# A fused two-layer kernel: modulation rows in parts over earlier half slots, two last outputs reordered, the first norm's blocks in one run

**Profiler page.** One profiled execution on the slowest core, in us unless ns is written; L12 is line 12 of the kernel. 1 busy time (PEld: TensorE's weight loads), 2 busy tenths in 40 slices (PEclk: granted clock), 3 DMA queues, 4 the chain that ended last, 5 costly groups with the idle time before them and its releaser, 6 DMA issues. The chain is left out here.

```text
span 1201.5 us, 12997 instructions
## 1 busy us (share of the span) xinstructions
PE 1079.2 (90%) x4360; PEld 523.1 (44%) x4360; DVE 873.8 (73%) x1606; ACT 525.1 (44%) x1100; POOL 169.4 (14%) x143
## 2 busy tenths in 40 slices
PE   6678867689998999898899899999998999999997
PEld 3436633444443444344344344444444444444443
DVE  4887775566666788977779699678897587785654
ACT  3656554245543465436255354154435163531421
POOL 3100000011111322122121131222202000200100
PEclk9857768589999999899999899999999999999999
DMA  8511110413230234213220012013020011020000
GB/s 269 176 53 53 36 35 19 175 53 88 88 88 1 68 107 125 78 54 111 73 85 27 19 35 73 25 44 101 27 70 10 1 53 36 18 71 0 1 36 35
DMA packets 47570, 75.53 MB, mean 63 GB/s; under 512 B 8368, under 2 KB 16048, under 8 KB 47376
## 3 DMA queue, kind: packets, MB, share of 16 engines
q1 hardware_dynamic: 47216, 74.62, 19.7%
q0 software_dynamic: 288, 0.09, 0.2%
HBM read 66.16 MB, written 8.54 MB: 62 GB/s over the span
## 5 line engine op out<-in xcount | busy, mean ns | idle before, releaser
L1491 PE MATMUL g_g<-h,wt 128*128 128x512 f16 x1728 | 400.6, 380 | 5.7 <-DVE hid L1794 3.1
L1491 PEld LDWEIGHTS g_g<-h,wt 128*128 128x128 bf16 (+1 forms) x1728 | 167.9, 98 | 223.2 <-issue 33.8
L1505 PE MATMUL g_d<-wt,parts 128*128 128x512 bf16 (+1 forms) x864 | 206.2, 381 | 5.2 <-DVE tmp L1624 2.7
L2114 ACT ACTIVATE parts<-hid 128x512 f16<-128x512 f32 x108 | 68.0, 629 | 303.0 <-DVE hid L1794 303.0
L1414 PE MATMUL g_o<-shared 128*128 128x512 f32 x384 | 183.7, 622 | 14.4 <-DVE tmp L1585 6.4
L1787 DVE SCALAR_TENSOR_TENSOR hid<-th,g_g 128x512 f32<-128x512 f32 x108 | 73.5, 681 | 126.8 <-ACT th L2107 126.7
L1505 PEld LDWEIGHTS g_d<-wt,parts 128*128 128x128 f16 x864 | 83.9, 99 | 113.6 <-issue 16.5
L2224 POOL TENSOR_TENSOR acc<-acc,sqh 128x512 f32<-128x512 f32 x52 | 76.6, 1474 | 299.8 <-ACT sqh L2120 299.8
L1414 PEld LDWEIGHTS g_o<-shared 128*128 128x128 f32 x384 | 75.1, 199 | 99.0 <-issue 72.8
L1799 DVE TENSOR_TENSOR parts<-hid,parts 128x512 f16<-128x512 f32 x108 | 89.7, 831 | 26.0 <-ACT parts L2114 25.9
L2207 POOL TENSOR_TENSOR g_rstd<-g_var,g_power 128x4 f32<-128x4 f32 x20 | 24.2, 1211 | 339.8 <-DVE g_var L1531 339.8
(11 more groups left out here) (319 smaller groups left out, 1522.3 us busy)
## 6 DMA issues: line engine op xcount, KB each, us to landing
shared<-in_w SPq DMA_DIRECT2D x48, 256.0 KB, 2.7
x<-in_codes SPq DMA_DIRECT2D x32, 264.0 KB, 3.1
w_raw<-in_wt SPq DMA_DIRECT2D x16, 512.0 KB, 3.5
x<-in_wmod SPq DMA_DIRECT2D x7, 1024.0 KB, 5.2
wmod<-in_wmod SPq DMA_DIRECT2D x5, 1024.0 KB, 11.6
codes_f<-x SPq DMA_DIRECT2D x32, 132.0 KB, 1.7
gates<-in_x SPq DMA_DIRECT2D x4, 1024.0 KB, 8.6
x<-in_x SPq DMA_DIRECT2D x4, 1024.0 KB, 7.2
```

Source lines behind the costliest of these rows:

```text
L1491: mm = nc.tensor.matmul(pg[i][:], wide[:, k, o:o + P], h16[f % 2][:, s, k], start=(s == 0 and k == 0), stop=(s == 1 and k == KD - 1))
L1505: mm = nc.tensor.matmul(pd[j][:], parts16[:, t % 3, s, j * P:(j + 1) * P], wd[:, m, :], start=(m == 0 and s == 0), stop=(done and s == 1))
L2114: nc.scalar.activation(parts16[:, t % 3, 0], hid[:, t % 2], ACT.Copy).then_inc(hi_ready, 1)
```

**Starting point.**

- time, median of three runs: 1203.2 us
- span of the profiled execution: 1201.5 us
- busy over the span: PE 1079.2 us (90%), DVE 873.8 us (73%), ACT 525.1 us (44%), POOL 169.4 us (14%)
- granted TensorE clock, 60 to 100 us: 0.50
- granted TensorE clock, 160 to 180, 180 to 200, 200 to 220 us: 0.67, 0.87, 0.64
- granted TensorE clock, 260 to 300 us: 1.00
- one row product of a section (line 525): 0.59 us least and median, 1.06 us longest, 40 in all
- last instruction of the head; first product of the groups stage: 213.75 us; 215.61 us

**Task.**

```python
x = L0_attn_x                                             # (2, 1024, 512)
mod = (_silu(L0_c) @ L0_wmod).reshape(2, 6, 1, -1)        # six "sections"
sa, ca, ga, sb, cb, gb = (mod[:, i] for i in range(6))
...
h = _layernorm(x) * (1 + ca) + sa
x = x + ga * _L0_attn_ref(h, ...)                         # k, q, v, alpha; scan:
    # delta = k_t (v_t - k_t H);  H = a H + (1 - a) * surprise * delta;  y_t = q_t H
    # then rms norm of y, and a projection with Wo
h = _layernorm(x) * (1 + cb) + sb
x = x + gb * _L0_ffn_ref(h, ...)                          # ternary weights
... # the same frame for layer 1: a decaying scan with three projections,
    # and a feed-forward part with integer codes; its own six sections
```

**Modification.** The rows of sections 2, 3 and 4 are no longer eight products in a run at `h` = 27, 31 and 35. Each is cut into four quarters in consecutive half slots, with the transposes to columns in a fifth; the first quarter is at `h` = -7 and the last columns at `h` = 7. The third group's projection waits until these sections are out of the bank that they share. At the scan's end in the head, row 0's outputs come ahead of row 1's state. In the prefix, all four token blocks of the first norm run in a row before the scan's step, and the scan's fourth step leaves the prefix for the side work of the tiles.

```diff
--- before.py
+++ after.py
@@ -223,7 +223,7 @@
 
     HALVES = 2 * HC * R
     BEGIN = (-26, -18, 6, 16)
-    FROM, TERNARY_FROM = -28, -18
+    FROM, TERNARY_FROM, SECTIONS_FROM = -28, -18, -7
     STEPS = WSTEPS * PAIRS
 
     def stages(h):
@@ -248,7 +248,7 @@
 
     def late_section(h):
 
-        n, stage = divmod(h - BEGIN[3] - 11, 4)
+        n, stage = divmod(h - SECTIONS_FROM, KD + 1)
         return (n + 2, stage) if 0 <= n < EARLY_SECTIONS - 2 else (None, None)
 
     block = ctx.enter_context(nc.Block())
@@ -487,6 +487,8 @@
             if h == BEGIN[0] + KD:
                 log_decays()
             inputs(h)
+            if late_section(h)[1] == KD - 1:
+                section_row(late_section(h)[0])
             casts(h)
         act.wait_ge(ready, 2)
         for n in range(HC):
@@ -502,7 +504,7 @@
                         settled(n - 1, b)
                     if r == 3:
                         kept_state(n, b)
-                    if late_section(h)[1] == 0:
+                    if late_section(h)[1] == KD - 1:
                         section_row(late_section(h)[0])
                     casts(h)
         for b in range(B):
@@ -512,18 +514,20 @@
 
     @block.tensor
     def _(pe):
-        def section_row(n):
+        def section_row(n, ks=range(KD)):
             a, j = SECTIONS[n]
-            pe.wait_ge(wmod_in[n % MS], 16 * (n // MS + 1))
-            if n == 1:
-                pe.wait_ge(mod_kept, 1)
-            elif n == 2:
-                pe.wait_ge(kq_ready, 8)
-            elif n:
-                pe.wait_ge(mod_out, n)
-            for k in range(KD):
+            if 0 in ks:
+                pe.wait_ge(wmod_in[n % MS], 16 * (n // MS + 1))
+                if n == 1:
+                    pe.wait_ge(mod_kept, 1)
+                elif n == 2:
+                    pe.wait_ge(kq_ready, 2 * 2)
+                elif n:
+                    pe.wait_ge(mod_out, n)
+            for k in ks:
                 mm = nc.tensor.matmul(prow, csilu[:, a, k, :], wmod[:, n % MS, k, :], start=(k == 0), stop=(k == KD - 1))
-            mm.then_inc(mod_row, 1)
+            if KD - 1 in ks:
+                mm.then_inc(mod_row, 1)
 
         def section_columns(n):
             pe.wait_ge(mod_kept, n + 1)
@@ -549,6 +553,8 @@
             t.then_inc(t_full, 1)
 
         def projection(u, j, ks=range(KD)):
+            if u == 2 and j == 0:
+                pe.wait_ge(mod_out, EARLY_SECTIONS)
             for k in ks:
                 if j == 0:
                     pe.wait_ge(h_ready, u * KD + k + 1)
@@ -671,9 +677,17 @@
             nc.tensor.matmul(py[b], at_chunk(scan, "LT", t)[:, 2], w[b][:, (n * R + REFINE) % 2], start=True, stop=False)
             nc.tensor.matmul(py[b], at_chunk(scan, "kqT", t)[:, 2], state[b][:, n % 2], start=False, stop=True).then_inc(y_full[b], 1)
 
+        def sections(h):
+            n, stage = late_section(h)
+            if n and stage < KD:
+                section_row(n, (stage,))
+            elif n:
+                section_columns(n)
+
         for h in range(FROM, 0):
             means(h)
             inputs(h)
+            sections(h)
         pe.wait_ge(ready, 2)
         for n in range(HC):
             for r in range(R):
@@ -682,10 +696,7 @@
                     residual(n, r, b)
                     means(h)
                     inputs(h)
-                    if late_section(h)[1] == 0:
-                        section_row(late_section(h)[0])
-                    if late_section(h)[1] == 2:
-                        section_columns(late_section(h)[0])
+                    sections(h)
                     if r == 0 and n:
                         if b == 0:
                             states(n - 1, 1)
@@ -694,9 +705,9 @@
                             outputs(n - 1, 1)
                 if r == R - 1:
                     states(n, 0)
+        outputs(HC - 1, 0)
         states(HC - 1, 1)
-        for b in range(B):
-            outputs(HC - 1, b)
+        outputs(HC - 1, 1)
         pe.wait_ge(ok_ready, 1)
         nc.tensor.transpose(pm[0][0:1, 0:P], okp[:, 3:4], ident[:]).then_inc(ok_t, 1)
 
@@ -952,6 +963,8 @@
         def late(h):
             for i in share(h, STEPS):
                 ternary(*ternary_step(i))
+            if late_section(h)[1] == KD:
+                section(late_section(h)[0])
 
         for h in range(FROM, 0):
             if h == BEGIN[0] + 8:
@@ -971,9 +984,6 @@
                 weighted(n, r, 0)
                 inputs(h + 1)
                 late(h + 1)
-                for at in (h, h + 1):
-                    if late_section(at)[1] == 3:
-                        section(late_section(at)[0])
                 if r == R - 1:
                     changes(n, 0)
                     states(n, 0)
@@ -1221,10 +1231,10 @@
     MIXES = (((0, 0),), ((0, 1),), ((0, 2), (1, 0)), ((0, 3), (1, 1), (2, 0)), ((1, 2), (1, 3), (2, 1)), ((2, 2), (2, 3)))
     mix_no = {m: n for n, m in enumerate(sum(MIXES, ()))}
 
-    PREFIX, PREFIX_STEPS = 7, (-6, -5, -4, -2)
+    PREFIX, PREFIX_STEPS = 7, (-6, -5, -4)
     STEPS = HC * (R + 1)
     SECTION, SECTION_PERIOD = 3, 6
-    SETTLED_AT = 41
+    SETTLED_AT = 43
 
     def scan_step(q):
 
@@ -1874,12 +1884,12 @@
             if q == -7:
                 y_squares(0)
             if q == -5:
-                for j in range(2):
+                for j in range(NJ):
                     first_attention(j)
                     norm_stats(0, j)
+                norm_sums(("x", 0))
             if q == -4:
-                norm_sums(("x", 0))
-                first_maxima()
+                norm_rows(("x", 0))
             if q == -3:
                 for k in range(KD):
                     first_rows(k)
@@ -1887,15 +1897,9 @@
             if q == -6:
                 y_rows(0)
             if q == -5:
-                first_attention(2)
-                norm_stats(0, 2)
-            if q == -4:
-                norm_rows(("x", 0))
+                first_maxima()
             down_steps(q)
             scan_second(q)
-            if q == -5:
-                first_attention(3)
-                norm_stats(0, 3)
             if q == -2:
                 first_bounds()
```

**Effect.** The kernel now needs 1.3% less time.

The changed kernel takes 1188.1 us, the median of four runs (1186.5 to 1189.6), against 1203.5 us for the kernel before (four runs, 1203.2 to 1203.9). The ratio is 0.987, with a 95% interval of 0.9856 to 0.9883: 15.4 us faster, where 9 were forecast. The profiled execution was the slowest of the four, 1189.6 us, with a span of 1187.6 us; it is compared with the span of 1201.5 us before.

A forecast was written before the change was run, and what follows sets the result against it. The scan was taken to bound the kernel in the late half slots, with row products ahead of its residual products on PE. The terms, -12 + 3 + 4 - 1 - 3 = -9 us, gave 1194.2 us, range 1186.5 to 1201.5.

The forecast's parts named there:

- Late half slots: Late in the head, taking three row runs from ahead of the scan's residuals frees about 12 us, less 3 for clock.
- the gross: Late half slots: DVE's waits beside three rows, 15.4 us less three times 1.0, about 12 us freed.
- The clock's term: Late half slots: without the dense runs, residual and mask products run nearer the lower clock, costing 3 us.
- Early half slots: Where the rows move: twelve quarters at 1.2 to 2.1 us, clock raised by denser stream, 4 us of cost.
- the strongest way to the other side: Early half slots: PE's clock stays low, some 15 us exposed, ending about 1207 us; chance of over 0.2% slower 0.06.
- The head's end: At the scan's end in the head, row 0's outputs fill PE's 1.71 us wait for row 1, saving 1 us.
- The prefix: Before the tiles: norm ready about 3 us earlier, leaving scan step saves 1, costs about 1 in tiles; 3 us saved.
- the scan step that leaves: In the prefix: the step moved to the tiles' side work saves 1 us before the tiles.
- The 1 us in the tiles: In the tiles, where PE is full: the scan step moved there costs about 1 us of PE.

**Why the prediction was right in its direction and too small.**

**The outcome and its main cause.** The change was forecast to save 9 us, to 1194.2 us, with a range of 1186.5 to 1201.5; it measured 1188.1 us, 15.4 under before. The main cause is that three section rows, runs of eight matmuls of about 5 us each, stood in front of the scan's residual products late in the head, and now run in quarters of 1.0 to 1.9 us where PE has room. With this part alone the kernel took 1194.6 us against 1203.9. Between the states after chunk 1 and chunk 3 the head takes 64.78 us in place of 77.73.

**Late half slots: right mechanism, wrong size, and this is the step that failed.** The prediction took the waits of DVE beside the three rows, 15.4 us, less 1.0 us for each slot, which makes 12.4 and was set as 12, and gave 3 back for a lower clock: 9 net. The trace shows 12.95 net. Two things were left out of the gross. The waits did not shrink to 1.0 us in each slot, but to 1.94, 0 and 0, a fall of 13.5 us. And 1.5 us of DVE's own section work moved away as well. The clock's term held: the granted clock fell to 0.50 from 0.67 and 0.87, and like stretches of seven half slots became 2.9 us longer, near the 3 that were set. Those terms give 13.5 + 1.5 - 2.9 = 12.1 of the 12.95. Most of the rest is luck: two waits of DVE at the start of chunk 2 fell from 1.03 and 1.83 us to 0.57 and 1.51, 0.8 us together, and they have about the same two lengths (0.57 and 1.51 or 1.52) in two kernels whose section rows stand late.

That not all of the gain is the rows' products was shown with these products left out of the kernel before: 1196.0 us, 8.07 us less in the two chunks. Of the other 4.88 us, 1.5 are DVE's own section work, which stayed late in that kernel. Another 1.9 are two waits of DVE in the hand-over of a section, 2.82 and 1.02 us in place of 1.94 and none. A row waits for DVE's work on the section before it, PE waits 1.34 and 1.54 us for that, and the scan's products stand behind it. The last 1.5 us are in smaller waits and were not taken apart. The Trainium skill, in "Trainium Architecture — The Big Picture", section "Inside one NeuronCore", says that each engine has its own instruction stream and meets the others only through semaphores. The trace agrees: PE stood 1.34 us ahead of a row product of 0.19 us until DVE's section work had come, and DVE then waited 2.82 us for PE.

**Early half slots: about right.** The prediction set 4 us of cost, with twelve quarters at 1.2 to 2.1 us and a clock that the denser stream would raise. Counted from the last common products ahead of the first quarter to the state after chunk 1, the trace shows 79.79 us in place of 75.43, a cost of 4.4 us, and the granted clock over 60 to 100 us at 0.78 and 0.74 in place of 0.50. With the quarters' products left out the clock was 0.50 there, and the stretch took 76.82 us. So the products cost 3.0 of the 4.4 us, though they are 17.3 us of work. The other 1.4 us come with the rest that moved there, DVE's section work and the hand-overs. Each of these stretches rests on one trace, though two traces with the quarters (79.79 and 79.71 us) and two with the rows late and whole (75.43 and 75.38) agree. The whole kernel took 1187.4 us without the products, from 1185.7 to 1192.0 in four runs, not distinguishable from 1188.1. The Trainium skill, in "TensorE: Matmul & The Clock Gate", section "What's actually happening", says that the throttled state is the default and that activity releases it. The traces agree: 0.74 to 0.78 in the two that have the quarters, 0.50 to 0.59 in the five that have no full row product there. So the strongest way to the other side, a clock that stays low and exposes 15 us, did not come about.

**What the prediction did not see: the cut and the place need each other.** With the rows whole at the early place the kernel took 1202.0 us, with the rows cut in two at the late place 1205.8 us; before it was 1203.9 and 1204.0. Early and in quarters it took 1194.6. Whole and early, the runs moved from one chain into another: ACT waited 7.03 us for the transposes of the preparation in place of 3.31, and the scan's first residual came at 83.35 us in place of 78.73. Late and halved, the two halves of the second row took 7.0 us in place of 5.20 and DVE still waited 6.21 and 2.08 us. Quarters at the late place were not tried, so that the late place spoils any cut is not shown.

**The head's end: right.** One us was forecast for row 0's outputs in a wait of PE, and 0.94 us came.

**The prefix: nearly right.** The prediction had 3 us for the norm, 1 for the scan step that leaves, and 1 back in the tiles, 3 net. Counted from the start of the groups stage, the norm's transposes come 3.09 us earlier and the first tile product 3.92 us. The 1 us in the tiles did not appear in the trace of the whole change: from the first tile product to the end it is 954.57 us before and 954.61 after. With these two parts alone the kernel took 1199.6 us, 4.3 us under before. Whether the moved step costs anything is not settled: over the eight traces that stretch lies between 953.1 and 957.7 us with no order that follows the changes in it.

**What stays open.** The stretches sum to 13.9 us, of which 0.5 us stood already ahead of the first moved product. The two parts measured alone sum to 13.6, and the medians differ by 15.4. The profiled execution of the changed kernel, 1189.6 us, was the slowest of four, 1186.5 the fastest. The missing 1.5 us lie within that spread and were not placed.

**What to carry to other kernels.**

Small work that is put behind a serial chain costs by its longest uninterrupted piece and by the waits that it brings into the engine's order, more than by its sum. Look for slots where the engine that it runs on is idle while another works, cut the work to the length of that idle time, and do both: here the place alone, and the cut alone (in halves), moved the time by 2 us or less, and both together, in quarters, by 9.3. When the waits beside moved work are summed, add the work of the other engines that goes with it, and read each engine's wait in the slots that keep it, not in one neighbour.

When two traces are compared by start times, an offset that stands ahead of the change is read as its effect. Here the last common products ahead of the change began between 54.63 and 57.63 us in eight traces, a spread of 3 us, where the early cost that was to be measured is 4.4.

**What the runs showed of the hardware that was not expected.**

Cutting a run of matmuls can lengthen it. Eight products took 5.20 us in one run and 3.57 + 3.44 us in two pieces with scan work between them, as more of them ran at the low clock (granted 0.67 in place of 0.87 over 180 to 200 us). It need not: another such run took 4.65 us whole and 2.91 + 1.88 us in two pieces. The other way round, twelve added pairs of products, 17.3 us in all, in a stretch at clock 0.50 raised it to 0.74 to 0.78 and set the scan back by only 3.5 us at its first state.
